# Typed edge pass: the sum by nodes moved from the end of a block's triples to behind the seventh of ten, and the row weighting moved ahead of the last column group

**Trace summary.** The page is one execution under the profiler, slowest core; times in us unless marked ns, Lnnn a source line. Parts: engine busy times, 40 slices in busy tenths (PEclk is TensorE's granted clock), DMA queues, the critical chain, the costliest instruction groups (busy, mean ns, idle before and its releaser), DMA issues. The chain is left out here.

```text
span 12250.1 us, 135724 instructions
## 1 busy us (share of the span) xinstructions
PE 6806.8 (56%) x46302; PEld 4998.2 (41%) x46302; DVE 6409.2 (52%) x6477; ACT 3120.3 (25%) x4717; POOL 6408.1 (52%) x6722
## 2 busy tenths in 40 slices
PE   9845444445444444447999994444444444444445
PEld 4322222323223222226998994333333333333334
DVE  4566666666666666663001004555555555555555
ACT  4333333333333333333000001111111111111112
POOL 4456666666666666660000004666666666666665
PEclk9966666666666666668999997666666666666667
DMA  9823223222222233236997994443334434433332
GB/s 388 340 85 96 96 87 96 92 90 96 89 94 96 86 97 96 86 97 229 392 392 305 392 391 108 96 97 95 94 94 96 96 96 96 97 94 94 95 96 67
DMA packets 471820, 1782.67 MB, mean 146 GB/s; under 512 B 176018, under 2 KB 242260, under 8 KB 350900
## 3 DMA queue, kind: packets, MB, share of 16 engines
q1 hardware_dynamic: 205620, 1135.92, 26.5%
q0 software_dynamic: 206272, 317.25, 11.7%
q10 hardware_dynamic: 59840, 328.38, 7.0%
HBM read 1206.15 MB, written 574.88 MB: 145 GB/s over the span
## 5 line engine op out<-in xcount | busy, mean ns | idle before, releaser
L1312 POOL DMA_INDIRECT big<-Pd,mt x3223 | 3040.8, 943 | 1689.7 <-issue 941.1
L553 PE MATMUL ps<-ring 128*128 128x490 bf16 x3223 | 1453.2, 532 | 2302.1 <-ACT Z L588 823.8
L474 DVE TENSOR_TENSOR ring<-ps,vw 128x2450 bf16<-128x2450 f32 x645 | 1741.4, 2700 | 731.0 <-remote 499.3
L440 POOL DMA_INDIRECT gv<-Yd,ix x1603 | 1512.1, 943 | 1033.3 <-issue 456.6
L440 POOL DMA_INDIRECT big<-Yd,ix x1620 | 1528.5, 944 | 900.8 <-issue 461.1
L553 PEld LDWEIGHTS ps<-ring 128*128 128x128 bf16 x3223 | 398.7, 124 | 3195.0 <-ACT Z L588 1087.6
L1341 DVE TENSOR_TENSOR ps<-ps,big 128x1024 f32<-128x1024 f32 x403 | 481.9, 1226 | 2215.4 <-DMA big<-Pd,mt 2198.2
L588 ACT ACTIVATE big<-ps 128x490 f32 x1603 | 931.3, 581 | 1610.5 <-PE ps L555 584.1
L588 ACT ACTIVATE Z<-ps 128x490 f32 x1620 | 941.0, 581 | 1508.6 <-remote 514.7
L1405 ACT ACTIVATE big<-ps 128x1024 bf16<-128x1024 f32 x269 | 275.2, 1023 | 3514.2 <-issue 3494.1
L1448 PE MATMUL ps<-idt,total 128*128 128x128 f32 x135 | 64.0, 474 | 1877.9 <-DVE total L1354 1218.8
(11 more groups left out here) (213 smaller groups left out, 11292.5 us busy)
## 6 DMA issues: line engine op xcount, KB each, us to landing
Yd<-big SPq DMA_DIRECT2D x196, 1024.0 KB, 8.8
Ah<-Z SPq DMA_DIRECT2D x108, 1568.0 KB
Ah<-big SPq DMA_DIRECT2D x108, 1568.0 KB
dr<-in_dstr SPq DMA_DIRECT2D x135, 1152.0 KB
big<-Ah SPq DMA_DIRECT2D x98, 1568.0 KB, 8.7
cb<-Ah ACTq DMA_DIRECT2D x98, 1568.0 KB, 8.9
cb<-Ah SPq DMA_DIRECT2D x98, 1568.0 KB, 8.8
Z<-Ah ACTq DMA_DIRECT2D x98, 1568.0 KB, 8.8
```

Source lines behind the costliest of these rows:

```text
L440: e.indirect_dma_start(gv[j][:, k, 0:64], None, table, bass.IndirectOffsetOnAxis(ap=ix[j][:, k:k + 1], axis=0)).then_inc(sm[f"g{j}"], 16)
L474: nc.vector.tensor_tensor(one[r][:, 0:m, :], bc_t(iof, m, W * NT), bc_f(vw[j][:, k], m, W * NT), ALU.is_equal)
L553: nc.tensor.matmul(PS[q][:, 0:W * NT], olo[r][:, c, :], one[r][:, c, :], start=True, stop=False)
L1312: e.indirect_dma_start(gv[j][:, k, :], None, Pd, bass.IndirectOffsetOnAxis(ap=mt[j][:, k:k + 1], axis=0)).then_inc(sm[f"g{j}"], 16)
```

**Old kernel.**

| what | value |
|---|---|
| time, median of 3 runs | 12242.02 us (12239.88 to 12249.78) |
| profiled execution, its own time | 12251.95 us |
| span of its trace | 12250.1 us |
| stretch 2500 to 4500 us, inside the typed pass: busy TensorE, VectorE, ScalarE, GpSimd | 976.90, 1352.13, 757.63, 1231.95 us |
| mean granted clock of TensorE in that stretch | 0.66 of full speed |
| DMA share in that stretch | 0.29 |
| oh products started in that stretch (L513) | 44 |

**Reference program.**

```python
# first layer: one matrix per edge type, edge weights, sum by destination
W = jnp.einsum('rb,bio->rio', comp, basis)
msg = node_feats[src] * norm
s = segment_sum(msg, etype * N + dst, num_segments=R * N).reshape(R, N, -1)
h = relu(jnp.einsum('rni,rio->no', s, W) + bias)
# second layer, twice, over the same edges: agg = A @ m, A[dst, src] a matrix of edge counts
agg = segment_sum(m[src] * norm[:, None], dst, num_segments=n_nodes)
```

**Patch.** TensorE does the sum behind chunk 21 (the seventh triple; in the short last block behind its last chunk), and then the last three triples. VectorE weights the gathered rows ahead of the sixth group of columns, and makes `oh` ahead of the second group; `prep` of the next block waits also for the sixth group of the block before.

```diff
+SUM_AT = 7
@@ vector, turn
                     columns(0)
                     if not first:
                         e.wait_ge(sm["mul"], b)
+                        e.wait_ge(sm[f"gb{GN - 1}"], b)
                     if not last:
                         prep(b + 1, 1 - j, 16 * (i + 1 + j), reg(e, b + 2))
-                    columns(1)
                     e.wait_ge(sm["pe"], n)
                     nc.vector.tensor_tensor(oh[:, 0:kn, :], bc_t(iof[:, 0:P], kn, P), bc_f(rl[j][:, 0:kn], kn, P), ALU.is_equal)
+                    columns(1)
                     columns(2)
...
                     columns(3)
                     columns(4)
-                    columns(5)
                     if first:
                         nc.vector.memset(big[:, o1:o1 + HD], 0.0).then_inc(sm["zj"], 1)
                     e.wait_ge(sm[f"g{j}"], 16 * KA * i + 16 * kn)
                     nc.vector.tensor_tensor(gv[j][:, 0:kn, 0:64], gv[j][:, 0:kn, 0:64], bc_f(pw[j][:, 0:kn], kn, 64),
                                             ALU.mult).then_inc(sm["mul"], 1)
+                    columns(5)
@@ tensor, turn
+                    def summed():
+                        e.wait_ge(sm["mul"], n)
+                        for k in range(kn):
+                            mm = nc.tensor.matmul(ag[j], gv[j][:, k, :], oh[:, k, :], start=(k == 0), stop=(k == kn - 1))
+                        mm.then_inc(sm["pe"], 1)
+
...
-                    e.wait_ge(sm["mul"], n)
-                    kn = LA if last else KA
-                    for k in range(kn):
-                        mm = nc.tensor.matmul(ag[j], gv[j][:, k, :], oh[:, k, :], start=(k == 0), stop=(k == kn - 1))
-                    mm.then_inc(sm["pe"], 1)
+                        if k == min(kn, 3 * SUM_AT) - 1:
+                            summed()
```

More of the change, by code:

```diff
@@ L544, in turn @@
                     n, free = reg(e, b + 1), [reg(e, KA * b + 3 * (t - 1)) for t in range(TR)]
-                    for k in range(LA if last else KA):
+                    kn = LA if last else KA
+                    def summed():
[3 more added lines that the diff above has]
+                        mm.then_inc(sm["pe"], 1)
+                    for k in range(kn):
                         g, c, t = k // GC, k % GC, k // 3
@@ L555, in turn @@
                         mm = nc.tensor.matmul(PS[q][:, 0:NT], olo[pr][:, pc, :], oex[pr][:, pc, :], start=False, stop=True)
-                        if k % 3 == 2 or k == (LA if last else KA) - 1:
+                        if k % 3 == 2 or k == kn - 1:
                             mm.then_inc(sm[f"cm{t % 2}"], 1)
-                    e.wait_ge(sm["mul"], n)
-                    kn = LA if last else KA
-                    for k in range(kn):
-                        mm = nc.tensor.matmul(ag[j], gv[j][:, k, :], oh[:, k, :], start=(k == 0), stop=(k == kn - 1))
-                    mm.then_inc(sm["pe"], 1)
+                        if k == min(kn, 3 * SUM_AT) - 1:
+                            summed()
                 short_pairs(e, turn, NA)
```

**Forecast.** No engine bounds the typed pass; a block is a round of waits, about 46 us. Expected 40 to 41 us: 5.5 us less, times 107, about 590 us, giving 11,650 us, range 11,400 to 12,050.

**Outcome.** Change in run time: +1.6%.

The changed kernel took 12446.68 us (median of 4 runs, 12440.44 to 12454.17), the kernel before 12245.9 us beside it (4 runs): ratio 1.0164, 95% interval 1.0146 to 1.0182. It is slower by 200.8 us; 590 us faster was forecast.

A forecast was written before the change was run, and what follows sets the result against it.

The forecast's parts named there:

- A block takes 46 us and is a round of waits: Typed pass: no engine is busy throughout; 1306 gathers in 2000 us are 43.5 blocks of 30, about 46 us each.
- The sum's 12.2 us at the block's end are lost time: Block's end: everything stops for the sum, VectorE idle 9.45 us; moving it loses 12.2 us, gets back about 6.
- TensorE's idle 7.82 us in mid-block: After chunk 21 TensorE waits 7.82 us for ScalarE; the moved sum fills this, ending some 6 us past it.
- a next floor: Floors below the expected 40 to 41 us block: VectorE 31 us; GpSimd 37 us, from 1232 busy and 372 issue gaps.
- The way to the other side: Remote wait follows gathers or stores, weighting waits for rows: 7 us a block lost against 6 saved, about 12,350 us; slower: 0.09.

**Why the prediction was wrong.**

The main cause of the loss of 200.8 us is the sum's new place behind the seventh triple of chunks (of ten in a block). With the sum put back at the block's end and the weighting left in its new place, the time was that of the kernel before (ratio 0.9994, 0.9985 to 1.0004); with the sum in its new place and the one-hot matrix back in its old one, the loss stayed (1.0149, 1.0132 to 1.0166). These two kernels differ in nothing but the sum's place. In the traces the loss lies in the waits: GpSimd issues 30 gathers a block, 37.5 us at 1.25 us each, in both kernels, and its two waits for TensorE grew from 9.3 to 11.0 us a block, VectorE's waits, for the sum and for column buffers, from about 15 to 17 us. The block grew by 1.8 us, and 107 blocks of that are 191 us. Why the new place lengthens the waits is read from the traces, not shown by a run of its own.

Point by point:

- *A block takes 46 us and is a round of waits.* Right: it was 46.24 us from the gathers' starts.
- *The sum's 12.2 us at the block's end are lost time, and 6 of them come off when it moves.* This step failed. When the sum moved, VectorE's wait ahead of the one-hot matrix did not shrink: 8.3 us a block before, 8.6 after. In the full kernel GpSimd issues ten gathers, 12.5 us, while TensorE finishes the block and does the sum, so taking the sum out of there shortens the round by little. And with every second gather left out of the kernel before, the sum at the block's end took 6.83 us, VectorE was busy for 2786.92 of 2800 us, and the sum cost nothing.
- *TensorE's idle 7.82 us in mid-block, ahead of the eighth triple, are room for the sum.* This step failed most. That hole is TensorE's own signal, which comes late: ScalarE and VectorE wait for the sixth triple, whose record ended 8.5 us before. It reached ScalarE 5.7 to 8.7 us late in all 95 blocks looked at, while gathers were still being issued; the seventh triple's came some 12 us late, after the stretch of gathers. A sum put there does not use up the hole, it makes a second one: in the changed kernel the sum takes 8.9 us right behind the seventh triple and its record ends at 3030.4, but VectorE, ScalarE and GpSimd get the signals of the sum and of the eighth triple only at 3036.8 to 3037.5, when the ten gathers issued meanwhile are over. VectorE's waits for column buffers, of which the hole was one, grew from 6.5 to 8.4 us a block.
- *GpSimd, 37 us, is only a next floor.* This step failed. The gathers were in the block's path already: with half of them left out, the block of the kernel before fell from 46.2 to 31.0 us. GpSimd stood at 37 us plus two waits on TensorE. Before, TensorE had gone through the seventh triple when the long stretch of gathers ended, and GpSimd waited 4.3 us for a signal that was on its way. After the change the stretch starts in the middle of a block, and its end finds the signal of the fifth triple still out. ScalarE's copies (3065.52) and TensorE's seventh triple (3067.59) follow only then, and GpSimd goes on at 3070.02; this wait is now 8.2 us on average. The wait for the sum fell from 5.0 to 2.8 us in return.
- *The way to the other side: the remote wait (the one that the profile puts down to no engine) follows the gathers or the stores, and the weighting waits for rows.* Its first half was the right mechanism as to the gathers: the late starts of ScalarE fell from 15.8 to 4.7 us a block with half of them left out. And in the kernel before no store moved data while the signals of the sixth and seventh triples were out. Its second half is false: the weighting had no idle time before it (0.0 us in the groups). Its 12,350 us lie nearer to the 12,447 than the forecast does, but by luck, as its 7 us a block were put on that second half.

Two runs bear on the late signals. With GpSimd's two waits taken out, which guard no data, the time rose to 1.0772 of the kernel before. With one of them set to the signal of the fifth triple in place of the seventh it was 1.0178, and the two waits came to 11.9 us: the pause moved and did not shrink. And the late signals are not the whole price: with half the gathers left out few are late, and yet the changed kernel took 10977 us and the kernel before 10647 us. There VectorE stood idle for 3.0 us a block in the changed kernel, 2.1 of them waiting for the sum before it could make the one-hot matrix.

The Trainium skill, "TensorE: Matmul & The Clock Gate", section "The cost: per-tile semaphore tail", counts some 26 ns for each semaphore increment in its fitted model. The signals that are on time in these traces agree with so small a tail: the shortest lag from a triple's modelled end to ScalarE's start, which counts more than the tail, is 0.20 us. The late ones beside gathers do not: 5 to 12 us in the kernel before, and the measurement decides here. The same page's section "The mechanism" has matmuls start and end strictly in order. The signals of the sum and of the eighth triple, 0.8 us apart in the records, reach their waiters in order, which agrees.

What stays open is what holds the signals. The matmuls' ends are modelled in the profile, so that the trace does not tell a late signal from a late end, nor whether the gathers' issue or their data movement does it. In the changed kernel both were over when the late signals came at 3036.8: the last gather was issued by 3034.7 and the last packets moved by 3036.0. But the sixth triple's signal of the kernel before came with both under way. No run separated these.

**What to carry to other kernels.**

A wait that ends in "remote", long behind the record that should have ended it, is no free room: ask first what ends it, by laying its ends beside the other engines' stretches. Every engine's work and waits add up to the block's length, so that sum does not tell which engine paces it. Leaving out half of an engine's work shows whether it is in the path: half the gathers less took 15.2 us off a block of 46.2 us. And a wait that guards no data can be worth its time: taking two of them out cost 7.5 us a block.

**What the runs showed of the hardware.**

- While GpSimd issues gathers without a pause (1.25 us each), TensorE's signals pass nearly on time for about the first 6 to 10 us. Later ones come late, by 5 to 12 us in the kernel before: 72 of 100 after the stretch (3.4 to 3.7 us behind the last of twenty gathers, 2.0 to 2.2 behind the last of ten in the changed kernel), 28 of 100 within it. ScalarE's and VectorE's signals to TensorE were not late in the same time: in the kernel before TensorE started at 3075.86, 0.05 us after ScalarE's end, and at 3067.37, 0.06 us after VectorE's.
- The late time, summed over a block's ten triples, follows the length of the stretch. In the changed kernel it was 8.2 us with stretches of 5 and 10 gathers, 22.5 us with 10 and 20, 28.5 us with 30; in the kernel before 4.7 us with 5 and 10 and 15.8 us with 10 and 20.
- The 60 passes of the sum took 12.2 us at the block's end beside gathers, 8.86 us behind the seventh triple, and 6.83 us at the block's end with half the gathers left out. The granted clock differed: 0.78, 0.76 and 1.00 of full speed in these stretches (1.00 is the 2.4 GHz level, the others a mix of 1.2 and 2.4 GHz). The first of the three also had 2.46 us of idle time between the passes, the others none. So the figures do not give the price of the gathers alone.
